# Layer norm of a graph layer: statistics of two groups combined in seven operations of eight columns, with one root and one reciprocal per pair

### Which function is being tuned?

```python
# x: 100000 x 128 f32; src, dst: 50000 int32, sorted by dst; W: 128 x 128
def _layernorm(x, axis=-1, eps=1e-05):
    m = jnp.mean(x, axis=axis, keepdims=True)
    v = jnp.var(x, axis=axis, keepdims=True)
    return (x - m) / jnp.sqrt(v + eps)

def reference(x, src, dst, W, b, agg_weight):
    row, col = src, dst
    messages = jnp.einsum('ei,oi->eo', x[col], W) + b
    out = jax.ops.segment_sum(messages * agg_weight, row, num_segments=x.shape[0])
    return _layernorm(x + out, axis=-1)
```

### What does the change do?

`bn_stats` leaves six numbers per node: count, mean and summed squared distance of the even and of the odd columns. `bn_aggr`, four calls for a group, is replaced by arithmetic on these numbers for the eight node columns of two groups, done when the odd group of the pair has its statistics. The order of VectorE's stages in a round becomes `split`, `invert`, `square`, `recentre`, `variance`, with `invert` and `recentre` one round later than before; they, and the root, run once per pair. `normalise` still runs per group, one round later. The new tiles are rings of two or four pairs; their allocations and semaphores are left out here.

```diff
-                def combine(g, u, n, period, m, mn):
-                    dve.wait_ge(s_stats, 4 * g + 4)
-                    dve.nop(nofuse=True)
-                    for j in range(4):
-                        V.bn_aggr(mv[:, u, j], stats[:, u, j]).then_inc(s_mv, 1)
+                def split(g, u, n, period, m, mn):
+                    if u % 2:
+                        dve.wait_ge(s_stats, 4 * g + 4)
+                        at_least(dve, s_y, 4 * g - 28)
+                        six = stats[:, u - 1:u + 1].rearrange("p r j s -> p (r j) s")
+                        V.tensor_tensor(apart[:, g // 2 % 2], six[:, :, 1], six[:, :, 4], ALU.subtract).then_inc(s_parted, 1)
+                        V.tensor_tensor(within[:, g // 2 % 2], six[:, :, 2], six[:, :, 5], ALU.add).then_inc(s_parted, 1)
+                        V.tensor_tensor(both[:, g // 2 % 4], six[:, :, 1], six[:, :, 4], ALU.add).then_inc(s_parted, 1)
+
+                def square(g, u, n, period, m, mn):
+                    if u % 2:
+                        p = g // 2
+                        dve.wait_ge(s_parted, 3 * p + 1)
+                        V.scalar_tensor_tensor(between[:, p % 2], apart[:, p % 2], 0.25, apart[:, p % 2], ALU.mult, ALU.mult
+                                               ).then_inc(s_between, 1)
+
+                def variance(g, u, n, period, m, mn):
+                    if u % 2:
+                        p = g // 2
+                        dve.wait_ge(s_between, p + 1)
+                        dve.wait_ge(s_parted, 3 * p + 2)
+                        at_least(dve, s_std, p - 1)
+                        V.scalar_tensor_tensor(var[:, p % 2], within[:, p % 2], 1.0 / D, between[:, p % 2], ALU.mult, ALU.add
+                                               ).then_inc(s_var, 1)
 
                 def invert(g, u, n, period, m, mn):
-                    dve.wait_ge(s_std, g + 1)
-                    V.reciprocal(rstd[:, u], std[:, u]).then_inc(s_rstd, 1)
+                    if u % 2:
+                        p = g // 2
+                        dve.wait_ge(s_std, p + 1)
+                        at_least(dve, s_y, 8 * (p - 3))
+                        V.reciprocal(rstd[:, p % 4], std[:, p % 4]).then_inc(s_rstd, 1)
 
                 def recentre(g, u, n, period, m, mn):
-                    dve.wait_ge(s_rstd, 2 * g + 1)
-                    V.scalar_tensor_tensor(shift[:, u], mv[:, u, :, 0], -1.0, rstd[:, u], ALU.mult, ALU.mult
-                                           ).then_inc(s_rstd, 1)
-
-                rounds([(fetch, 0), (add_x, 13), (select, 7), (moments, 13), (invert, 14), (combine, 13),
-                             (recentre, 14)])
+                    if u % 2:
+                        p = g // 2
+                        dve.wait_ge(s_rstd, 2 * p + 1)
+                        V.scalar_tensor_tensor(shift[:, p % 4], both[:, p % 4], -0.5, rstd[:, p % 4], ALU.mult, ALU.mult
+                                               ).then_inc(s_rstd, 1)
+
+                rounds([(fetch, 0), (add_x, 13), (select, 7), (moments, 13), (split, 13), (invert, 15), (square, 13),
+                        (recentre, 15), (variance, 13)])
...
                 def spread_of(g, u, n, period, m, mn):
-                    act.wait_ge(s_mv, 4 * g + 4)
-                    nc.scalar.activation(std[:, u], mv[:, u, :, 1], ACT.Sqrt, bias=eps[:]).then_inc(s_std, 1)
+                    if u % 2:
+                        p = g // 2
+                        act.wait_ge(s_var, p + 1)
+                        at_least(act, s_rstd, 2 * (p - 3) - 1)
+                        nc.scalar.activation(std[:, p % 4], var[:, p % 2], ACT.Sqrt, bias=eps[:]).then_inc(s_std, 1)
 
                 def normalise(g, u, n, period, m, mn):
-                    act.wait_ge(s_rstd, 2 * g + 2)
+                    p, half = g // 2, u % 2 * 4
+                    act.wait_ge(s_rstd, 2 * p + 2)
                     at_least(act, s_st[u], 16 * n)
                     for j in range(4):
-                        nc.scalar.activation(y[:, u, j], h[:, u, j], ACT.Identity, bias=shift[:, u, j:j + 1],
-                                             scale=rstd[:, u, j:j + 1]).then_inc(s_y, 1)
-
-                rounds([(keep_sums, 0), (spread_of, 3), (normalise, 4)])
+                        nc.scalar.activation(y[:, u, j], h[:, u, j], ACT.Identity, bias=shift[:, p % 4, half + j:half + j + 1],
+                                             scale=rstd[:, p % 4, half + j:half + j + 1]).then_inc(s_y, 1)
+
+                rounds([(keep_sums, 0), (spread_of, 3), (normalise, 5)])
```

More of the change, by code:

```diff
@@ L197, in gnn_resnorm_kernel @@
         stats = sb("stats", [P, R, 4, 6])
[L198 to L201, removed]
+        apart = sb("apart", [P, 2, 8])
+        within = sb("within", [P, 2, 8])
+        both = sb("both", [P, 4, 8])
+        between = sb("between", [P, 2, 8])
+        var = sb("var", [P, 2, 8])
+        std = sb("std", [P, 4, 8])
+        rstd = sb("rstd", [P, 4, 8])
+        shift = sb("shift", [P, 4, 8])
         baw = sb("baw", [P, D])
@@ L288, in gnn_resnorm_kernel @@
         s_stats = sem("s_stats")
-        s_mv = sem("s_mv")
+        s_parted = sem("s_parted")
+        s_between = sem("s_between")
+        s_var = sem("s_var")
         s_std = sem("s_std")
```

### What does the profiler show before the change?

The page is one execution under the profiler, slowest core; times in us unless marked ns, Lnnn a source line. Parts: engine busy times, 40 slices in busy tenths (PEclk is TensorE's granted clock), DMA queues, the critical chain, the costliest instruction groups (busy, mean ns, idle before and its releaser), DMA issues.

```text
span 910.9 us, 24271 instructions
## 1 busy us (share of the span) xinstructions
PE 727.1 (80%) x7773; PEld 544.9 (60%) x7773; DVE 852.5 (94%) x3868; ACT 650.7 (71%) x1683; POOL 604.4 (66%) x608
## 2 busy tenths in 40 slices
PE   3869999999638877878779787787878877878774
PEld 2835555555226666666667666676667666666664
DVE  7978999999558999999999999999999999999997
ACT  0147777777514777788778877787777887877788
POOL 3047777776657777777777777677777777777710
PEclk9969999999857999998998989989899899999998
DMA  2011111110043676766676666666666667666753
GB/s 73 2 27 35 39 44 41 38 37 26 19 130 108 204 212 216 221 216 214 206 216 207 215 206 212 205 210 209 209 221 206 208 212 218 204 214 204 216 175 124
DMA packets 81229, 141.20 MB, mean 155 GB/s; under 512 B 19553, under 2 KB 20589, under 8 KB 81101
## 3 DMA queue, kind: packets, MB, share of 16 engines
q1 hardware_dynamic: 62476, 110.55, 36.3%
q0 software_dynamic: 18624, 29.08, 13.0%
HBM read 87.64 MB, written 51.93 MB: 153 GB/s over the span
## 4 chain that ended last, share of the span: by engine, by line
DVE 62%; issue 6%; POOL 4%; ACT 1%; DMA 1%; PE 0%; ACTq 0%; DVEq 0%; POOLq 0%
DVE stats L994 16%; DVE h L988 11%; DVE sel L979 10%; DVE rest L977 8%; DVE xl L982 7%; DVE mv L1000 7%; POOL xg L517 3%; DVE rstd L1004 1%; POOL place_scratch L480 1%; DVE shift L1008 1%; ACT y L1087 1%; DVE now L965 1%; DMA xg<-in_x,now 1%; PE bank L719 0%; ACT aggT L1074 0%
## 5 line engine op out<-in xcount | busy, mean ns | idle before, releaser
L517 POOL DMA_INDIRECT xg<-in_x,now x441 | 449.5, 1019 | 172.8 <-issue 129.8
L1087 ACT ACTIVATE y<-h,shift,rstd 128x128 f32<-128x128 f32 x784 | 320.1, 479 | 0.1
L719 PE MATMUL bank<-wT,aggT 128*128 128x128 f32 x1568 | 242.9, 301 | 0.0
L719 PEld LDWEIGHTS bank<-wT,aggT 128*128 128x128 f32 x1568 | 203.9, 203 | 28.3 <-issue 11.7
L689 PE MATMUL bank<-sel,xg 128*128 128x308 bf16 (+11 forms) x685 | 171.9, 264 | 24.0 <-DVE xl L982 23.6
L480 POOL DMA_INDIRECT place_scratch<-word_col,place_row x141 | 141.8, 1006 | 55.9 <-issue 51.2
L691 PE MATMUL bank<-sel,rest 128*128 128x308 bf16 (+11 forms) x685 | 178.0, 263 | 0.0
L994 DVE BATCH_NORM_STATS2 stats<-h 128x6 f32<-128x128 f32 x784 | 168.9, 275 | 0.2
L693 PE MATMUL bank<-sel,xl 128*128 128x308 bf16 (+11 forms) x685 | 168.4, 263 | 0.0
L1081 ACT ACTIVATE std<-mv,eps 128x4 f32<-128x4 f32 x196 | 58.3, 298 | 132.8 <-DVE mv L1000 132.6
L988 DVE SCALAR_TENSOR_TENSOR h<-bank,aw,xt 128x512 f32<-128x512 f32 x196 | 145.4, 742 | 0.8 <-PE bank L719 0.4
(11 more groups left out here) (154 smaller groups left out, 932.3 us busy)
## 6 DMA issues: line engine op xcount, KB each, us to landing
xt<-in_x SPq DMA_DIRECT2D x195, 256.0 KB, 3.7
out<-y SPq DMA_DIRECT2D x195, 256.0 KB, 2.3
xg<-in_x,now POOLq DMA_INDIRECT x441, 2.9
hi_row<-hi_scratch SPq DMA_DIRECT2D x50, 128.0 KB
place_scratch<-word_col,place_row POOLq DMA_INDIRECT x141
place_scratch<-scattered SPq DMA_DIRECT2D x1, 441.0 KB, 3.6
scattered<-place_scratch SPq DMA_DIRECT2D x1, 441.0 KB, 3.3
src_rows<-in_src SPq DMA_DIRECT2D x1, 192.0 KB
```

Source lines behind the costliest of these rows:

```text
L517: nc.gpsimd.indirect_dma_start(out=xg[:, m, k], out_offset=None, in_=x, in_offset=bass.IndirectOffsetOnAxis(ap=now[:, m, k, 0:1], axis=0)) ...
L719: last = nc.tensor.matmul(OUT[u % RO][:, nodes[j]], aggT[:, u % RO, nodes[j]], wT[:], start=False, stop=True, skip_group_check=True)
L1087: nc.scalar.activation(y[:, u, j], h[:, u, j], ACT.Identity, bias=shift[:, u, j:j + 1], scale=rstd[:, u, j:j + 1]).then_inc(s_y, 1)
```

### How long did it take before?

| | before |
|---|---|
| median of 3 runs | 910.63 us |
| profiled execution, its own time | 912.77 us |
| its span in the trace | 910.9 us |
| TensorE's mean granted clock | 0.925 of full speed |
| VectorE busy | 852.5 us, 94% of the span |
| TensorE matmul busy | 727.1 us, 80% |
| ScalarE busy | 650.7 us, 71% |
| GpSimd busy | 604.4 us, 66% |
| chain that ended last | VectorE 62%, issue 6%, GpSimd 4% |

### What was predicted before the run?

VectorE was taken to bound the pipeline. From 910.6 us, less 28 for shorter VectorE work over 98 pairs, plus 1.6 for ending with two groups to normalise, came 884 us, 8 times in 10 between 874 and 898.

### Faster or slower?

Slower: a run takes 5.3% more time than it did.

The changed kernel takes 959.14 us (median of 8 runs, 957.51 to 960.23) against 910.79 us before (8 runs, 910.31 to 912.0): a ratio of 1.0527, 95% interval 1.0516 to 1.0539. The profiled execution took 959.44 us, with a span of 957.7 us. The forecast was 884 us.

The account below looks back on a forecast made before the run.

Parts of the forecast that it names:

- An even group has nothing behind its statistics: VectorE, end of an even group's round: nothing remains there and h follows the statistics directly; before, 0.53 us per group.
- VectorE bounds the pipeline: Where the change acts, VectorE was taken as the limit, busy 375.84 of 380 us from 500 to 880 us.
- Seven operations at 0.77 us per pair, a gain of 28 us: VectorE, end of odd group's round: seven operations take 0.77 us per pair against 1.06, gaining 28 us over 98 pairs.
- The burst gives ScalarE slack of two microseconds: ScalarE's work in bursts of two groups: its 4.7 us and TensorE's 2.57 fit in three rounds, some 9.2 us.
- the right rival: ScalarE: a copy of sums behind two normalises, 3.3 us, makes projection late and h wait; ending slower had chance 0.07.
- The size of that rival, 925 us: Copies late behind ScalarE's two normalises: a round of 3.3 us would give about 925 us; ending slower had chance 0.07.

### Why was the prediction wrong?

**The main cause** is the order of ScalarE's work. With normalise bound to a pair's shift, ScalarE runs two normalises of 1.6 us before it copies the degrees of the next pair to be projected (the number of edges of each node, needed for the bias) out of PSUM; the projection of that pair's even group on TensorE needs this copy, and VectorE's h (x plus the projected sums) needs the projection. With that one copy put ahead of the second normalise and nothing else changed, the kernel took 893.17 us instead of 959.14, 0.9787 of the kernel before. With the old statistics kept and only the order of ScalarE's work taken over (and with it the reciprocal and the shift one round later), it took 955.4, 1.0461 of the kernel before. In the changed kernel h waited 64.0 us in all, against 0.4 us for TensorE before; the shorter work on VectorE gave some 20 us back, and the kernel took 48.4 us more.

**An even group has nothing behind its statistics.** This held: in the changed trace the next h starts 0.78 us after the statistics of an even group, the time of the statistics alone.

```profile
610.52 0.87 DVE L1000 BATCH_NORM_STATS2 stats<-h 128x6 f32<-128x128 f32 x4
611.30 0.74 DVE L994 SCALAR_TENSOR_TENSOR h<-bank,aw,xt 128x512 f32<-128x512 f32 x1
```

**VectorE bounds the pipeline.** This was so before, and again with the order mended by normalise one round later (VectorE busy 346.9 of 350 us). It was not so in the changed kernel, where VectorE was busy 343.06 of 380 us.

**Seven operations at 0.77 us per pair, a gain of 28 us.** The term was too small: they took 0.85, from 607.44, 0.78 us behind the start of the statistics, where the reciprocal used to start, to the next h at 608.29. That is a gain of 0.21 per pair instead of 0.29, some 20 us over 98 pairs. The kernel with the copy moved gained 912.73 - 893.17 = 19.6 us. By parts: the split began 0.12 us behind the reciprocal's old place (0.19 allowed), its three operations took 0.25 (0.21 allowed), and the four behind them 0.48 (0.37 allowed). The three operations of the split start 0.08 to 0.09 us apart, not 0.07, and what follows the reciprocal (square, shift, variance, h) starts 0.11 to 0.14 us after the operation ahead of it. That this is the wait for a result, as the prediction had it, is not shown: h needs no result of the seven, and square needs only the difference of the means, which had ended 0.19 us before it started. The Trainium skill ("Vector Engine (DVE) Microarchitecture Reference", section 5.2, under "Rate slope and fixed cost") gives about 75 ns per instruction and 1.04 ns per column, an estimate of 83 ns for eight columns. The split agrees with its 0.08 to 0.09 us; the operations behind it are above that estimate.

**The burst gives ScalarE slack of two microseconds.** This is the step that failed. The prediction named the right rival, late copies behind two normalises, gave a slower kernel a chance of 0.07, and dismissed this one by counting 4.7 us on ScalarE and 2.57 on TensorE against three rounds, some 9.2 us. That is the account of the odd group. The even group's projection also needs the degrees of both groups, which are copied in the odd group's round, so it carries the same 4.8 us on ScalarE and has one round less: from the shift's end at 608.21, 4.84 us to the end of the copy at 613.05 and 1.81 us to the end of the projection at 614.86, 6.65 us, against two rounds of VectorE that end at 614.23. Before, with one normalise in the way, a copy of degrees ended 2.8 us after its shift (602.89 to 605.67) and its projection ended at 607.38, 1.6 us before the h at 608.97 wanted it:

```profile
605.09 0.58 ACT L1077 CAST deg<-bank 64x512 bf16<-64x512 f32 x1
606.10 1.28 PE L719 MATMUL bank<-wT,aggT 128*128 128x128 f32 x8
608.97 0.74 DVE L988 SCALAR_TENSOR_TENSOR h<-bank,aw,xt 128x512 f32<-128x512 f32 x1
```

In the changed kernel the copy could have gone early: the degrees were ready at 608.58 and were copied at 612.47. ScalarE takes its work strictly in the order of the program, and a stage whose data are ready stands behind one whose turn is first. The Trainium skill ("PSUM — Partial Sum Buffer", section "Engine vs sequencer instructions") calls ScalarE's queue strictly first in, first out; this trace agrees, with the 3.9 us for which the degrees lay ready.

**The size of that rival, 925 us.** It came out at 959. The prediction took a round as long as two normalises, 3.3 us (3.45 were measured), and had no term for TensorE's clock: its 2.57 us per group were read at a granted clock of 0.94, and in the changed kernel they were 2.82 (310.25 us for 110 groups) at 0.87. TensorE's waits of 0.83 and 1.62 us were followed by the slower of its two clock levels, 1.2 instead of 2.4 GHz: the granted clock was 0.95 from 608.2 to 614.9 us and 0.80 from 614.9 to 621.9. The changed kernel in these two stretches, by engine (TensorE, its weight loads, VectorE, ScalarE, GpSimd; then granted clock, DMA share, GB/s):

```profile
608.20:614.90 6.70, 4.25 (x43) 3.54 (x40) 6.00 (x28) 5.55 (x14) 5.17 (x6) 0.95 0.59 170
614.90:621.90 7.00, 7.00 (x67) 5.47 (x67) 6.44 (x27) 4.06 (x11) 4.18 (x5) 0.80 0.70 225
```

In the second stretch TensorE has no gap, and yet the cycle runs through it: the slow matmuls delay the odd projection too, the next h waits 0.52 us, the next shift is late, and the next wait follows. With unused matmuls in these two waits the granted clock was 1.00, and the kernel took 915.13 us, 1.0027 of the kernel before. Of the 7.4% between the mended order (0.9787) and the change (1.0527), 2.4 remained with the clock held and 5.0 went. The unread matmuls hardly stood in the way: the even projection started 0.10 us after the end of the copy of degrees with them and without (605.35 to 605.45, and 613.05 to 613.15), so 2.4 is about what the late copy costs at the full clock. The late copy starts the loss, and the clock makes about two thirds of it. Off this loop the clock made no difference: two kernels with a mended order (the copy of degrees moved, or normalise one round later) both took 893 us, at a granted clock of 1.00 and of 0.95 in the steady stretch. Nor did the kernel before lose by it, though its clock fell too: in slices of 1 us from 500 to 860 us it was at the lower level 13 times, in about every second cycle of four groups, and the projection still ended in time. In the changed kernel that came 26 times, once in every cycle, and there the next h waits for the slow matmuls.

What stays open: the change is 0.7% slower than the old statistics in the same order (1.0527 against 1.0461), though its VectorE work is shorter. The granted clock of the two, 0.87 and 0.91, goes with that. So does the place of the split: it stands ahead of the reciprocal, and the shift ends 1.55 us after the start of the statistics (606.66 to 608.21) instead of 1.40 (605.45 to 606.85 with the old statistics in the same order), an estimate of 7 us over 49 cycles of four groups where some 6 us are in question. No run isolates either.

### What carries over to other kernels?

When a change binds two items into a pair, follow every consumer that stands behind the burst in the same engine's fixed order, and count the rounds that the earliest of them has, not the latest; a small copy that feeds another engine can be the one. Such a loop can set the end though each engine in it has time to spare (in the changed kernel VectorE was busy 343 of 380 us, TensorE 310, ScalarE 266); the profile shows it by the fact that no engine is full any more and the chain passes from one to the next. Before giving the change up, look for the one copy to move: here it turned a loss of 5.3% into a gain of 2.1%.

### What did the runs show of the hardware?

In the changed kernel TensorE's clock fell after waits of only 0.83 and 1.62 us in a stretch in which it was otherwise busy, and a matmul of 308 columns then started 0.26 us before its follower (615.08 to 615.34) instead of 0.13 (618.54 to 618.67). The Trainium skill ("TensorE: Matmul & The Clock Gate", section "A second HAM failure mode: psum-queue depth-cycling") tells of a clock that oscillates between its two levels where TensorE idles briefly between groups of matmuls; the traces of the change agree, with 0.87 granted and 1.00 once the two waits were filled. How much TensorE idles does not settle it by itself: of the 350 us from 500 to 850 it idled 64.7 in the change (granted clock 0.87), 65.7 with the copy of degrees moved (1.00) and 70.8 in the kernel before (0.94). Matmuls whose result nobody reads made the changed kernel 44 us faster (959.14 to 915.13; the kernel before took 2 us more in the second of these sessions).
